# Halved normalisations with transposes beside them, loads issued a stage earlier, and projections beside the masked maximum in a four-layer graph network

**Profile.** How to read it: one execution, slowest core, us unless ns; L and a number is a source line. 1 busy time by engine, 2 the same in 40 slices (tenths; PEclk the granted TensorE clock), 3 DMA queues, 4 the chain that set the end, 5 groups by cost and what they waited for, 6 DMA issues and landing times. The chain is left out here.

```text
span 1730.7 us, 45770 instructions
## 1 busy us (share of the span) xinstructions
PE 1246.7 (72%) x18543; PEld 1171.8 (68%) x18544; DVE 1274.8 (74%) x2254; ACT 541.6 (31%) x1073; POOL 361.4 (21%) x202
## 2 busy tenths in 40 slices
PE   4667777499999999999841038777446777777358
PEld 3266676499999999999830037777336667677358
DVE  6888887655555555545558979999768999999733
ACT  0057777200000000000016823333234666666311
POOL 1400000000000000000000018888403545555200
PEclk6867878699999999999955559999768999999779
DMA  0012223570000000000015755555005333332183
GB/s 10 1 63 103 102 102 138 212 323 2 3 2 3 2 2 2 2 3 2 2 59 189 227 190 205 194 192 192 1 13 215 134 130 140 116 140 92 60 331 115
DMA packets 43002, 173.72 MB, mean 100 GB/s; under 512 B 14443, under 2 KB 16020, under 8 KB 42148
## 3 DMA queue, kind: packets, MB, share of 16 engines
q1 hardware_dynamic: 42452, 169.45, 26.9%
q0 software_dynamic: 336, 1.20, 0.2%
HBM read 127.19 MB, written 43.44 MB: 99 GB/s over the span
## 5 line engine op out<-in xcount | busy, mean ns | idle before, releaser
L1093 PE MATMUL psum<-work,count 128*128 128x192 f16 x6250 | 518.1, 246 | 31.1 <-issue 28.9
L1093 PEld LDWEIGHTS psum<-work,count 128*128 128x128 f16 x6250 | 516.7, 98 | 32.5 <-issue 29.8
L1588 PE MATMUL psum<-count 128*128 128x100 f16 (+1 forms) x1875 | 188.5, 208 | 87.9 <-DVE count L1685 61.2
L1038 DVE SCALAR_TENSOR_TENSOR work<-psum,small,work 128x96 f32<-128x96 f32 x250 | 79.4, 318 | 225.5 <-PE psum L1093 225.5
L1588 PEld LDWEIGHTS psum<-count 128*128 128x128 f16 x1875 | 162.8, 98 | 105.6 <-DVE count L1685 56.2
L1653 POOL TENSOR_TENSOR count<-count 128x1000 bf16<-128x1000 f32 (+1 forms) x75 | 166.8, 2225 | 181.7 <-ACT count L1637 181.7
L1399 POOL TENSOR_TENSOR count<-count 128x970 bf16<-128x970 f32 (+1 forms) x75 | 166.7, 2237 | 180.6 <-ACT count L1392 180.6
L1360 PE MATMUL psum<-count 128*128 128x98 f16 x625 | 98.8, 210 | 146.6 <-DVE count L1407 108.5
L1589 PE MATMUL psum<-count 128*128 128x100 f16 (+1 forms) x1875 | 187.5, 207 | 0.0
L878 ACT ACTIVATE work<-work 128x2400 f32<-128x2400 f32 x3 | 6.6, 2202 | 572.7 <-DVE work L865 572.7
L1589 PEld LDWEIGHTS psum<-count 128*128 128x128 f16 x1875 | 165.8, 98 | 0.0
(11 more groups left out here) (283 smaller groups left out, 2727.8 us busy)
## 6 DMA issues: line engine op xcount, KB each, us to landing
count<-bucket_rows_by_dst SPq DMA_DIRECT2D x50, 800.0 KB, 4.3
count<-bucket_rows_by_src SPq DMA_DIRECT2D x50, 800.0 KB, 4.2
count_f<-count SPq DMA_DIRECT2D x5, 4000.0 KB, 31.1
count<-count_turned SPq DMA_DIRECT2D x25, 800.0 KB, 5.4
count<-count_f SPq DMA_DIRECT2D x17, 800.0 KB, 4.2
count_turned<-x SPq DMA_DIRECT2D x25, 416.0 KB, 2.4
count_turned<-x SPq DMA_DIRECT2D x25, 384.0 KB, 2.4
work<-count_f SPq DMA_DIRECT2D x8, 800.0 KB, 4.2
```

Of the source, the lines that this page charges most:

```text
L1093: last = nc.tensor.matmul(bank[i % BANKS], count16[:, j, i * P:(i + 1) * P], y[par][:, j, :], start=(j == 0), stop=(j == TILES - 1))
L1588: nc.tensor.matmul(slot(b, i, width), hot[:, t0 + i, :], high[:, of, at:at + width], start=True, stop=False, skip_group_check=True)
```

**Old kernel.**

| | us |
|---|---|
| median of 3 runs | 1731.84 |
| range | 1730.62 to 1734.12 |
| profiled execution, own time | 1732.54 |
| its span | 1730.7 |
| PE / DVE / ACT / POOL busy | 1246.7 / 1274.8 / 541.6 / 361.4 |

**Reference program.**

```python
h = max(layernorm(x), 0); x = x + propagate(h)        # out = 0.9*spmm(out) + 0.1*h, 10 steps, then / theta
h = max(layernorm(x), 0); x = x + gat(h)              # hW = h@W; softmax over incoming edges and a self loop of
                                                      # leaky_relu(a_src[src]+a_dst[dst]); tanh(sum + bias)
h = max(layernorm(x), 0); x = x + h + dot(h)          # 4 heads: exp(clip(q.k)) weights, normalised, times v
h = max(layernorm(x), 0); x = x + mean(h[src])@W + b  # mean over incoming edges, max(degree, 1)
```

**Modification.**

1. The normalisation works in halves of 13 and 12 tiles, takes the end of the stage before it into its block, and lets other engines work in it: TensorE transposes the first half of the nodes while the second is finished, ScalarE and VectorE copy them.
2. In the first attention the projections, their copies and the high and low parts move into the block of the masked maximum; only the source row is projected before it. The loop's accumulator starts at the node's own message in place of zero, so the end of the stage loses two passes.
3. Weights are loaded during the normalisation. The first bucket rows and ids of a loop are loaded in the stage ahead. The end of each loop's round issues the first loads of a round `k + 1`, so the DRAM tensors have one more entry, filled in the propagation; the next stage waits for them.
4. In the last stage at most four loads of transposed counts are under way at first.
5. In the counting, the mean and centred values of x are computed between the last two copies, and ids are stored one tile earlier in SyncE's order.

```diff
+                    mean_of_x(one_chain)
                     copy_first(TILES)
+                    variance_of_x(one_chain)
...
-                    def tile(t, counts=True, of_ids=True):
-                        if of_ids:
-                            store_ids(t, 0, t)
+                    def tile(t, counts=True, of_ids=True, next_ids=True):
                         sp.wait_ge(copied, act_copied_after(t, IDS_BATCH))
...
                             store_turned(t, 0)
+                        if next_ids:
+                            store_ids(t + 1, 0, t + 1)
+                        if counts:
                             sp.wait_ge(copied, act_copied_after(t, 3))
                             store_turned(t, 1)
...
+            vector_before(dve)
+            nc.vector.tensor_reduce(some(mean, 0), some(x, 0), AX.X, ALU.add)
+            link(nc.vector.tensor_reduce(some(mean, 1), some(x, 1), AX.X, ALU.add))
             link(nc.vector.tensor_scalar(mean, mean, 1.0 / D, None, ALU.mult))
...
+            for k in range(2):
+                nc.vector.tensor_tensor(some(h, k), some(x, k), each_node(mean, k), ALU.subtract).then_inc(centred, 1)
+            vector_between(dve)
+            for k in range(2):
+                dve.wait_ge(squared, halves_before + k + 1)
+                link(nc.vector.tensor_reduce(some(rstd, k), some(square, k), AX.X, ALU.add))
+                nc.vector.tensor_scalar(some(rstd, k), some(rstd, k), 1.0 / D, EPS, ALU.mult, ALU.add).then_inc(varied, 1)
+            for k in range(2):
+                dve.wait_ge(rooted, halves_before + k + 1)
+                link(nc.vector.reciprocal(some(mean, k), some(rstd, k)))
+                nc.vector.scalar_tensor_tensor(some(h, k), some(h, k), 0.0, each_node(mean, k), ALU.max, ALU.mult).then_inc(ready, 1)
+            vector_after(dve)
...
+    def weights_and_asrc(pe):
+        pe.wait_ge(loaded, 64)
+        nc.tensor.transpose(turned_w, w[0:D, 0:D], m["ident"][0:D, 0:D]).then_inc(pe_step, 1)
...
+        for b in range(3):
+            nodes.turn(pe, b)
+        pe.wait_ge(dve_step, 2)
...
+        spread_asrc(0)
+        for b in range(3, NCH):
+            nodes.turn(pe, b)
+        for b in range(1, NCH):
+            spread_asrc(b)
...
+    def nodes_by_vector(dve):
+        for b in range(1, NCH):
+            nodes.copy(dve, nc.vector.tensor_copy, b, nodes.by_dve)
+        for b in range(1, NCH, 2):
+            copy_asrc(dve, nc.vector.tensor_copy, b)
...
+                if t == 17:
+                    load_spread(sp, 0, 0, SRC)
+                elif t == 18:
+                    load_spread(sp, 0, 0, DST)
+                elif t == 19:
+                    load_cols(sp, 0)
+                elif t == 21:
+                    load_spread(sp, 0, 1, SRC)
+                elif t == 22:
+                    load_spread(sp, 0, 1, DST)
...
-            for t in range(2, TILES):
+            for t in range(1, TILES):
                 mask(act, t)
-                if t == 2:
-                    nc.scalar.copy(high[:, :, 0:D + 1], hw[:, :, 0:D + 1]).then_inc(halves, 1)
+                if 8 <= t < 13:
+                    act.wait_ge(hw_made, t - 7)
+                    nc.scalar.copy(hw[:, 5 * (t - 8):5 * (t - 8) + 5, :], hw_bank[t - 8]).then_inc(hw_copied, 1)
+                if t == 14:
+                    act.wait_ge(hw_copied, 5)
+                    nc.scalar.copy(high[:, :, 0:D + 1], hw[:, :, 0:D + 1]).then_inc(high_made, 1)
...
+            pool.wait_ge(high_made, 1)
+            nc.gpsimd.tensor_tensor(low[:, :, 0:D + 1], hw[:, :, 0:D + 1], high[:, :, 0:D + 1], ALU.subtract)
...
+            dve.wait_ge(own_made, 1)
+            nc.vector.tensor_tensor(result[:, :, 0:D], hw[:, :, 0:D], per_node(own), ALU.mult)
+            nc.vector.tensor_scalar(result[:, :, D], own, 1e-16, None, ALU.add)
...
         end_round(nc, S.values())
+        first_loads(nc.sync, k + 1)
...
-            link(nc.vector.tensor_tensor(sq, hw[:, :, 0:D], per_node(own), ALU.mult))
-            link(nc.vector.tensor_tensor(sq, sq, result[:, :, 0:D], ALU.add))
-            link(nc.vector.tensor_tensor(sq, sq, per_node(total), ALU.mult))
-            nc.vector.tensor_tensor(sq, sq, bias.unsqueeze(1).broadcast_to([P, TILES, D]), ALU.add).then_inc(summed, 1)
...
+    def load_ahead(sp):
+        for k, name in enumerate(("L2_gnn_qW", "L2_gnn_kW")):
+            sp.dma_start(w[:, k * D:(k + 1) * D], ins[name]).then_inc(loaded, 16)
...
+        gat_landed(sp)
+        first_loads(sp, 0)
+        sp.wait_ge(loaded, 48)
...
+            nc.gpsimd.memset(result, 0.0)
+            nc.gpsimd.tensor_tensor(x, x, h, ALU.add)
...
+    UNDER_WAY = 4
+
     def load_first(sp):
         for t in range(READY):
+            if t >= UNDER_WAY:
+                sp.wait_ge(tile_loaded[t - UNDER_WAY], 16)
             load_turned(sp, t)
...
-    def ahead(sp):
+    def load_ahead(sp):
+        dot_landed(sp)
...
+    def low_parts(dve):
+        for k, (t0, t1) in enumerate(HALVES_OF_NODES):
+            dve.wait_ge(high, k + 1)
+            nc.vector.tensor_tensor(parts[:, t0:t1, A:A + D], h[:, t0:t1, :], parts[:, t0:t1, 0:D], ALU.subtract)
```

More of the change, by code:

```diff
@@ L845, in tiled, with nothing_here, __init__, layernorm_relu @@
     return v.rearrange("p (t d) -> p t d", d=D)
-def layernorm_relu(nc, x, h, square, mean, rstd, name, ahead=None):
-    chain = Count(nc, f"{name}_dve_chain")
-    centred, squared, rooted = (nc.alloc_semaphore(f"{name}_{w}") for w in ("centred", "squared", "rooted"))
-    with nc.Block() as block:
[L853 to L856, removed]
+HALVES_OF_NODES = ((0, 13), (13, TILES))
+def nothing_here(eng, *_):
+    pass
+class Norm:
+    def __init__(self, nc):
+        self.chain, self.uses = Count(nc, "norm_dve_chain"), 0
+        self.centred, self.squared, self.varied, self.rooted = (nc.alloc_semaphore(f"norm_half_{w}") for w in ("centred", "squared", "varied", "rooted"))
+def layernorm_relu(nc, norm, x, h, square, mean, rstd, ready, sync=nothing_here, tensor=nothing_here, gpsimd=nothing_here, vector_before=nothing_here,
+                   vector_between=nothing_here, vector_after=nothing_here, scalar_before=nothing_here, scalar_after=nothing_here):
+    chain, centred, squared, varied, rooted = norm.chain, norm.centred, norm.squared, norm.varied, norm.rooted
+    halves_before = 2 * norm.uses
+    norm.uses += 1
+    def some(v, k):
+        t0, t1 = HALVES_OF_NODES[k]
+        return v[:, t0:t1]
+    def each_node(v, k):
+        t0, t1 = HALVES_OF_NODES[k]
+        return v[:, t0:t1].unsqueeze(2).broadcast_to([P, t1 - t0, D])
+    with nc.Block() as block:
+        @block.sync
+        def _(sp):
+            sync(sp)
+        @block.tensor
+        def _(pe):
+            tensor(pe)
+        @block.gpsimd
+        def _(pool):
+            gpsimd(pool)
         @block.vector
@@ L875, in _ @@
+            vector_after(dve)
         @block.scalar
         def _(act):
[L877 to L880, removed]
+            scalar_before(act)
+            for k in range(2):
+                act.wait_ge(centred, halves_before + k + 1)
+                nc.scalar.activation(some(square, k), some(h, k), ACT.Square).then_inc(squared, 1)
@@ L883 @@
+            for k in range(2):
+                act.wait_ge(varied, halves_before + k + 1)
+                nc.scalar.activation(some(rstd, k), some(rstd, k), ACT.Sqrt).then_inc(rooted, 1)
+            scalar_after(act)
 class Residual:
@@ L1146, in pipeline, with __init__, out, turn @@
         body(s, s % turn, lambda lag, s=s: 0 <= s - lag < TILES)
[L1149 to L1166, removed]
+NODE_GROUPS = [(g, min(4, TILES - g)) for g in range(0, TILES, 4)]
+class Turned:
+    def __init__(self, nc, m, h, hT, name):
+        self.nc, self.m, self.h, self.hT = nc, m, h, hT
+        self.ready, self.turned = nc.alloc_semaphore(f"{name}_nodes_ready"), nc.alloc_semaphore(f"{name}_nodes_turned")
+        self.by_act, self.by_dve = nc.alloc_semaphore(f"{name}_groups_by_act"), nc.alloc_semaphore(f"{name}_groups_by_dve")
+    def out(self, b):
+        return self.m["psum"][0:D, b * CH:b * CH + NODE_GROUPS[b][1] * P]
+    def turn(self, pe, b):
+        g, n = NODE_GROUPS[b]
+        pe.wait_ge(self.ready, 1 if g + n <= HALVES_OF_NODES[0][1] else 2)
+        for i in range(n):
+            last = self.nc.tensor.transpose(self.out(b)[:, i * P:(i + 1) * P], self.h[:, g + i, :], self.m["ident"])
+        last.then_inc(self.turned, 1)
+    def copy(self, eng, copy, b, done):
+        g, n = NODE_GROUPS[b]
+        eng.wait_ge(self.turned, b + 1)
+        copy(self.hT[:, g * P:(g + n) * P], self.out(b)).then_inc(done, 1)
 GW = D + 2
@@ L1221, in mask @@
         nc.scalar.activation(masks[t % 2], counts[t % 3], ACT.Relu, scale=-BIG, bias=big_col).then_inc(masked, 1)
[L1223 to L1273, removed]
-                last = nc.vector.tensor_copy(hw[:, 5 * b:5 * b + 5, :], ps[:, (2 + b) * CH:(2 + b) * CH + 5 * GW].rearrange("p (t n) -> p t n", n=GW))
```

(174 more changed lines are left out.)

202 lines of the change are left out of this document (82 added, 120 removed).

**Forecast.** Large matmul loops keep their work, so only short stages between them, where one engine works and others idle, can shrink: 24 - 3 + 7 + 24 + 13 + 7 = 72 us saved, giving 1660 us, 8 in 10 between 1642 and 1682.

**After the run.** Change in run time: -3.4%.

| | before | after |
|---|---|---|
| median, us | 1732.98 (4 runs) | 1675.37 (4 runs) |
| range, us | 1730.62 to 1734.22 | 1673.17 to 1677.72 |
| ratio after / before | | 0.9664, 95% interval 0.9653 to 0.9676 |
| profiled execution, its own time | 1732.54 | 1673.17 |
| its span | 1730.7 | 1671.3 |

What follows compares the result with a forecast made beforehand.

Steps and rivals of the forecast that it cites:

- The stretch up to the first maximum saves 24 us: First attention, propagation's end to first masked maximum: 49.0 us become 13 of normalisation plus about 11 of transposes, rows, copies.
- Work beside the maximum costs 3 us: First attention's masked maximum: copies, the high parts and four extra loads beside it give 3 us back.
- Loading ahead saves 7 us at the first loop and 8.5 us at the second: Attention loops: early loads take the first's 6.95 us and next short wait, and nearly all the second's 9.19 us.
- Finishing chain 7 us, third normalisation 2.5 us, transposes and weights 6 us: Between the attentions: 15.0 us chain loses two passes and tanh wait; halves overlap in normalisation; transposes, weights 10.0 to 3.5.
- Counting saves 7 us: Counting stage: the 8.03 us gap takes in mean and subtraction, 5 us; earlier id stores perhaps 2 us.
- one pass of 2.66 us moved to GpSimd, halves and split parts save 5 us: Last stage: one 2.66 us pass goes to GpSimd, and halves and split parts save 5 us; part of 13 us.
- TensorE would start its last program within 2 us of its values: Last stage: TensorE, starting at 1661.57 with values ready near 1654, starts within 2 us with four loads; part of 13.
- a lower clock in propagation: Propagation: closer-packed stages drop granted clock 0.98 to 0.86, 546 us become 622, ending near 1736; slower by over 0.2%: 0.03.

Runs made afterwards that it cites:

- only four tiles ahead: Changed kernel, but only four tiles of transposed counts loaded ahead of the last program, the fifth issued when the first sum is done; 1661.45 us, ratio 0.9576.

**Why the prediction was nearly right, and where it missed.**

The forecast was 1660 us within 1642 to 1682 us and the kernel takes 1675.37 us: 57.6 us saved in place of 72. **The kernel is faster because the short stretches between the large loops got shorter:** the loops themselves kept their length (the second one 319.0 us before, 318.7 us after), and the short stretches lost about 75 us, of which a new wait of 11 us in the last stage and 3.7 us in the maxima were given back. Over the whole span VectorE stands idle for 42.2 us less and works for 17.2 us less. By stages, the last one came out 4.5 us longer where 13 us less were forecast; all others together saved 64 us where 59 were forecast. That those 5 us soften the miss is luck.

- *The stretch up to the first maximum saves 24 us.* With the two passes that end the propagation it fell from 54.45 to 28.02 us, 26.4 us. The normalisation takes 13.2 us as forecast (14.0 before), and what follows it 9.2 us in place of 34.8, where 11 were forecast; 49.0 less 13 and 11 is 25 and not 24, a slip of 1 us. With the projections alone put back ahead of the maximum the kernel took 1682.17 us, 5.4 us more by the ratios, and 6.7 us more of idle time stand ahead of the maxima, so the projections carry 5 to 7 us; the rest goes with transposes inside the normalisation, weights that are there when needed, and copies on two engines, and no run separates these.
- *Work beside the maximum costs 3 us.* It cost 3.7 us, but not through the copies or the loads that the forecast named, so the size is right by luck. One VectorE pass took 7.22 us in place of 3.49 us while GpSimd subtracted. With that subtraction on VectorE behind the maxima all passes take 3.49 us.
- *Loading ahead saves 7 us at the first loop and 8.5 us at the second.* The stretch ahead of the first loop fell by 7.7 us, and the wait ahead of the second from 9.19 to 0.71 us. With these loads put back alone the kernel took 1688.42 us, 13 us more than the changed one, with waits of 6.0 and 9.0 us in its trace. The step holds; the two are worth 13 us rather than 15.5.
- *Finishing chain 7 us, third normalisation 2.5 us, transposes and weights 6 us.* They saved 7.9, 2.0, and, with the first loads of the second loop, 18.6 us where 14.5 were forecast. The extra is mostly in the projections, which take 12.7 us in place of 16.5: VectorE's 25 subtractions of them span 12.3 us in place of 14.7 us. The granted clock in that stretch was 1.00 (2.4 GHz throughout) after a stretch in which TensorE had been busy for 3.88 of 4.70 us; before the change it averaged 0.82 after one with 5.56 of 10.0 us. This was not forecast.
- *Counting saves 7 us.* It saved 4.8 us in the profiled run. The gap takes in the mean as forecast (8.03 us became 1.40 us), but VectorE then waits 2.5 us at the end of the block, so that the propagation's set-up begins 4.9 us earlier (314.21 in place of 319.12 us). The wait for stored ids, 19.1 us in all, vanished too, yet the last sum of the counting came only 1.3 us earlier (305.49 in place of 306.82 us): at the same line VectorE now waits 8.1 us for TensorE and 7.3 us for nothing that the profile names, and ScalarE waits 56 us for TensorE's transposes there, as it did. In seven profiles of kernels with the same code up to that point the end of propagation lies between 852.2 and 858.9 us, so this term is known to a few microseconds only.
- *In the last stage, one pass of 2.66 us moved to GpSimd, halves and split parts save 5 us.* The finishing chain and the normalisation fell by 2.8 and 4.3 us. The step holds.
- **The step that failed: TensorE would start its last program within 2 us of its values, since only four loads are under way.** It started 18.7 us behind them, against 7.4 us before. The forecast blamed the 7.4 us on the twelve loads under way and took the limit for the cure, without asking where SyncE waits for it. The data was no reason: in the kernel before, the first of the twelve loads was issued at 1636.62 us and landed 4.3 us later, 13 us before the values were ready. And SyncE waits for landings inside the block of the normalisation; its last issue there is at 1593.94 us, 10.8 us after the values are ready, and no engine leaves a block before all have reached its end. TensorE starts 7.6 us behind the end of that issue, as far as it started behind its values before. With the limit taken away the kernel took 1662.41 us and TensorE started 7.9 us behind its values; with the same limit kept but waited for in the last block, 1661.93 us and 4.95 us. So the limit as it was placed costs 13 us, nearly all of the 14.4 us that are missing from the saving. Even without it TensorE would not have started within 2 us of its values: 5 to 8 us are left in each kernel without it.
- *What these 5 to 8 us are stays open.* In five traces a few packets on the instruction queues arrive 2 to 4 us before TensorE starts, and none in the 15 us ahead of them in the changed kernel. The first of them comes 4 to 5 us behind the block's end where the data queue stays full until then or nearly so (the kernel before, the changed one from the end of SyncE's last issue, twelve loads at once: TensorE starts 7.4, 7.6 and 7.9 us behind), and 2 to 2.6 us behind it where the queue is about to run empty (only four tiles ahead, or the limit kept in the last block: 5.3 and 4.95 us). TensorE's program there stands behind a branch, and at the block of the masked maximum, which begins without one, its first matmul came 0.3 us behind VectorE's last copy. So it looks like a load of code for a program behind a branch, which queued data can lengthen. This rests on the coincidence in five traces; no run took the branch or the code load away. And a branch alone does not cost it: with the limit kept in the last block, SyncE's first issue behind the same branch came 1.1 us after the values were ready. The Trainium skill, page "Runtime: NRT & Kernel Launch", section "Instruction fetch mechanics", says that a taken branch outside the fetched window forces a DMA fetch before execution can go on; the traces agree with it in that instruction packets come ahead of each start.

The forecast named a lower clock in propagation as the strongest way to a slower kernel. It did not come: the granted clock in its loop is 0.99 before and 1.00 after, and a matmul takes 246 ns on average in both, 6250 times.

**What to carry to other kernels.**

A wait that is put into one engine's queue ahead of a block's end is a wait of all engines. Here that cost 13 us, and the limit that SyncE waited for brought nothing in any place. Loads may be issued early, but those whose issue itself waits belong behind the block's end, where only the loading engine is held. When a start is late behind ready values, look at what every queue did last before it, SyncE's issues included, before blaming the bytes in flight.

**What the runs showed of the hardware.**

- A VectorE pass with two SBUF inputs stood still while a GpSimd subtraction ran. GpSimd's took 6.68 us from 936.26 to 942.94 us; VectorE's pass began at 939.07 us, took 7.22 us in place of 3.49 and ended 3.35 us after GpSimd, as though nearly all of its work ran behind it. With the subtraction on VectorE instead no pass was long. That GpSimd in its turn waited for the pass that was running when it began, until 938.2 us, is likely but not shown: an addition of nearly its size (2400 elements) took 5.26 us on GpSimd beside VectorE's short operations. The Trainium skill, page "SBUF — State Buffer", section "SBUF: two separate sides", says that a VectorE operation with two SBUF inputs and a GpSimd operation that reads SBUF share ports, and that whichever starts first holds them for the whole instruction while the other blocks fully; the two durations agree with that.
- TensorE's program behind a branch at the start of the last block began 4.95 to 7.9 us after the block could end, in five kernels, though its values and its first tiles were there. SyncE, behind the same branch, issued its first load 1.1 us after it in the one kernel where it had one to issue at once.
